# Folding a tile's 512 sums to 128 by one VectorE reduction in place of two GpSimd additions

## The edit

One `tensor_reduce` on VectorE for each tile reads the 512 sums as 128 x 4 and writes the 128 of `cur2`. GpSimd's two additions a tile are gone, and so are the last tile's two on VectorE and the buffer `folded`. `part` has three buffers in place of two, and the reduction and `add_tile` follow a tile by two tiles in place of three.

```diff
-ADD_AT, ADD_LAG = 3, 3
+ADD_AT, ADD_LAG = 3, 2
+PARTS = 3
...
-        part = sb("part", [P, 2, GROUP * UNITS])
-        folded = sb("folded", [P, 2 * UNITS])
+        part = sb("part", [P, PARTS, GROUP * UNITS])
...
-                total = part[:, tile % 2, :]
+                total = part[:, tile % PARTS, :]
                 if i == 0:
-                    wait(pool, folds_done, 2 * (tile - 2) + 1)
+                    wait(pool, folds_done, tile - PARTS + 1)
...
-            def fold(tile, i):
-
-                if i == 0:
-                    wait(pool, folds_done, 2 * tile)
-                    pool.wait_ge(sums_done, sums_before(tile + 1))
-                    nc.gpsimd.tensor_tensor(folded[:], part[:, tile % 2, 0:2 * UNITS], part[:, tile % 2, 2 * UNITS:],
-                                            ALU.add).then_inc(folds_done, 1)
-                else:
-                    pool.wait_ge(folds_done, 2 * tile + 1)
-                    wait(pool, acc2_added, tile - 1)
-                    nc.gpsimd.tensor_tensor(cur2[:, tile % 2, :], folded[:, 0:UNITS], folded[:, UNITS:],
-                                            ALU.add).then_inc(folds_done, 1)
...
                     add_product(tile, i)
-                    if tile > 0 and i < 2:
-                        fold(tile - 1, i)
...
+            def fold(tile):
+
+                dve.wait_ge(sums_done, sums_before(tile + 1) if tile < LAST_TILE else sums_before(tile) + LAST_ADDS)
+                wait(dve, acc2_added, tile - 1)
+                nc.vector.tensor_reduce(cur2[:, tile % 2, :],
+                                        part[:, tile % PARTS, :].rearrange("p (h u) -> p u h", u=UNITS), AX,
+                                        ALU.add).then_inc(folds_done, 1)
...
-                    dve.wait_ge(folds_done, 2 * (tile + 1))
+                    dve.wait_ge(folds_done, tile + 1)
...
-            def fold_last():
-
-                added = part[:, LAST_TILE % 2, :]
-                dve.wait_ge(sums_done, sums_before(LAST_TILE) + LAST_ADDS)
-                dve.wait_ge(folds_done, 2 * LAST_TILE)
-                nc.vector.tensor_tensor(folded[:], added[:, 0:2 * UNITS], added[:, 2 * UNITS:],
-                                        ALU.add).then_inc(last_folded, 1)
-                dve.wait_ge(last_folded, 1)
-                nc.vector.tensor_tensor(cur2[:, LAST_TILE % 2, :], folded[:, 0:UNITS], folded[:, UNITS:],
-                                        ALU.add).then_inc(last_folded, 1)
...
                     if k == ADD_AT and tile >= ADD_LAG:
+                        fold(tile - ADD_LAG)
                         add_tile(tile - ADD_LAG)
...
             for tile in range(ALL_TILES - ADD_LAG, LAST_TILE - 1):
+                fold(tile)
                 add_tile(tile)
-            fold_last()
+            fold(LAST_TILE - 1)
+            fold(LAST_TILE)
             add_tile(LAST_TILE - 1)
             add_tile(LAST_TILE)
...
-                pe.wait_ge(last_folded, 2)
+                pe.wait_ge(folds_done, ALL_TILES)
```

More of the change, by code:

```diff
@@ L300, in build_program @@
         folds_done = sem("folds_done")
-        last_folded = sem("last_folded")
         last_summed = sem("last_summed")
@@ L462, in add_up @@
                     add_product(tile, i)
-                    if tile > 0 and i < 2:
-                        fold(tile - 1, i)
             def add_up_last():
-                for i in range(2):
-                    fold(LAST_TILE - 1, i)
                 for i in range(LAST_ADDS):
```

## What the kernel has to compute

```python
e = jnp.stack([tbl_f[ids[:, f]] for f in range(32)], axis=1)      # (1024, 32, 32)
x0 = prev = e
for W in (filter_0, filter_1):          # (1, 32*32, 128), (1, 32*128, 128)
    z = jnp.einsum('bhd,bmd->bhmd', x0, prev).reshape(b, h * m, d)
    prev = relu(jnp.einsum('bpd,pn->bnd', z, W[0]))
    outs.append(prev)
z = jnp.sum(jnp.concatenate(outs, axis=1), axis=-1)               # (1024, 256)
h = jnp.concatenate([z, dense_ctx], axis=1)
h = jnp.maximum(h @ W_top1 + b_top1, 0.0)
h = jnp.maximum(h @ W_top2 + b_top2, 0.0)
y = h @ W_top3
```

## The kernel as it stood

| what | us |
|---|---|
| time, median of 3 runs (lowest to highest) | 278.07 (277.84 to 278.32) |
| the profiled execution: its own time | 278.07 |
| its span, slowest core (all cores) | 276.3 (269.2 to 276.3) |
| TensorE matmuls busy | 246.8 (89%) |
| VectorE busy | 197.8 (72%) |
| ScalarE busy | 172.6 (62%) |
| GpSimd busy | 215.9 (78%) |

### Its profile

The page is one execution under the profiler, slowest core; times in us unless marked ns, Lnnn a source line. Parts: engine busy times, 40 slices in busy tenths (PEclk is TensorE's granted clock), DMA queues, the critical chain, the costliest instruction groups (busy, mean ns, idle before and its releaser), DMA issues.

```text
span 276.3 us, 3918 instructions; the slowest of 8 cores (269.2 to 276.3 us)
## 1 busy us (share of the span) xinstructions
PE 246.8 (89%) x990; PEld 181.1 (66%) x990; DVE 197.8 (72%) x590; ACT 172.6 (62%) x600; POOL 215.9 (78%) x209
## 2 busy tenths in 40 slices
PE   7374986994999989997999799989998999999997
PEld 6252764582766866765668466767676767888885
DVE  0344839738955998399957996599739983969971
ACT  1232780473565974786559565787489747998642
POOL 2771687385879899997999798879787996989840
PEclk9978695998699999999999999999999999999999
DMA  4572773775681760481028301460000000000000
GB/s 135 104 207 46 83 107 47 86 85 185 74 123 37 86 112 21 47 121 42 4 37 133 59 2 10 82 132 0 1 0 2 1 0 1 0 4 1 0 2 0
DMA packets 11185, 15.34 MB, mean 56 GB/s; under 512 B 2329, under 2 KB 4906, under 8 KB 11162
## 3 DMA queue, kind: packets, MB, share of 16 engines
q1 hardware_dynamic: 9850, 13.97, 30.7%
q0 software_dynamic: 1024, 0.53, 1.9%
q10 hardware_dynamic: 288, 0.59, 0.8%
HBM read 14.16 MB, written 0.92 MB: 55 GB/s over the span
## 4 chain that ended last, share of the span: by engine, by line
PE 57%; DMA 12%; DVE 10%; issue 8%; SPq 7%; ACT 4%; POOL 1%; DVEq 0%; POOLq 0%
PE mix L802 16%; PE mix L804 14%; PE mix L803 14%; PE layer_ps L782 8%; DVE prod L663 7%; DMA window<-fields_scratch 6%; ACT prod L522 4%; DMA fields_scratch<-land 3%; SPq L395 2%; DVE pairs L620 2%; SPq L389 2%; DMA ids_sb<-in_ids_t 2%; PE mix L842 1%; DVE cur_lo L638 1%; SPq L400 1%
## 5 line engine op out<-in xcount | busy, mean ns | idle before, releaser
L522 ACT ACTIVATE prod<-mix,x 128x128 f32<-128x128 f32 x560 | 155.6, 381 | 74.1 <-PE mix L804 72.4
L663 DVE SCALAR_TENSOR_TENSOR prod<-mix,x,prod 128x128 f32<-128x128 f32 x464 | 127.5, 338 | 42.6 <-PE mix L804 24.7
L802 PE MATMUL mix<-w_hi,cur_hi 128*128 128x512 f32 x256 | 117.1, 458 | 12.0 <-DVE prod L663 11.1
L804 PE MATMUL mix<-w_hi,cur_lo 128*128 128x512 f32 x256 | 102.3, 400 | 0.0
L803 PE MATMUL mix<-w_lo,cur_hi 128*128 128x512 f32 x256 | 102.2, 399 | 0.0
L802 PEld LDWEIGHTS mix<-w_hi,cur_hi 128*128 128x128 f32 x256 | 49.6, 194 | 40.0 <-DVE prod L663 18.1
L803 PEld LDWEIGHTS mix<-w_lo,cur_hi 128*128 128x128 f32 x256 | 49.7, 194 | 15.2 <-issue 6.8
L804 PEld LDWEIGHTS mix<-w_hi,cur_lo 128*128 128x128 f32 x256 | 49.3, 193 | 11.1
L439 POOL TENSOR_TENSOR part<-part,prod 128x512 f32<-128x512 f32 x43 | 55.1, 1281 | 0.7 <-ACT prod L522 0.6
L439 POOL TENSOR_TENSOR part<-prod 128x512 f32<-128x512 f32 x32 | 41.3, 1291 | 15.0 <-ACT prod L522 14.4
L443 POOL TENSOR_TENSOR part<-part,prod 128x512 f32<-128x512 f32 x31 | 41.9, 1351 | 12.0 <-DVE prod L663 9.4
(11 more groups left out here) (59 smaller groups left out, 99.0 us busy)
## 6 DMA issues: line engine op xcount, KB each, us to landing
window<-fields_scratch SPq DMA_DIRECT2D x28, 256.0 KB, 9.6
prod<-in_w SPq DMA_DIRECT2D x7, 256.0 KB
base<-fields_scratch SPq DMA_DIRECT2D x7, 256.0 KB, 6.2
top<-in_top SPq DMA_DIRECT2D x2, 512.0 KB, 9.1
fields_scratch<-land SPq DMA_DIRECT2D x14, 64.0 KB
land<-in_table,idx POOLq DMA_INDIRECT x32, 4.8
fold_b<-in_fold_b ACTq DMA_DIRECT2D x1, 320.0 KB
fold_a<-in_fold_a SPq DMA_DIRECT2D x1, 320.0 KB
```

Source lines behind the costliest of these rows:

```text
L522: op = nc.scalar.activation(prod[:, tile % PROD_TILES, i, cols], mix[(n * STEPS + s) % MIX_BANKS][:, cols], ACT.Copy, scale=x0[:, n, j, h: ...
L663: nc.vector.scalar_tensor_tensor(so_far, mix[(n * STEPS + s) % MIX_BANKS][:, cols], x0[:, n, j, h:h + 1], so_far, ALU.mult, ALU.add).then_ ...
L802: nc.tensor.matmul(bank[:], hi, w1_hi[:, cols], start=True, stop=False)
L804: nc.tensor.matmul(bank[:], lo, w1_hi[:, cols], start=False, stop=True).then_inc(mix_done, 1)
```

## Forecast, written ahead of the run

TensorE, busy 246.8 us, was taken to set the end, waiting in the second layer for VectorE's multiply-adds. A net +0.3 us in each of seven slabs, +2 us, on 278.1 us gave 280.0 us, between 276.5 and 283.0.

## Measured

New time over old: 1.0389, so slower.

The changed kernel takes 288.7 us (287.77 to 289.81), against 277.95 us for the kernel before in the same measurement: a ratio of 1.0389, with an interval of 1.0349 to 1.043. It is slower by 10.7 us where about 2 us were forecast.

A forecast was written before the change was run, and what follows sets the result against it.

The forecast's parts named there:

- the sum: Whole kernel: 278.1 us before plus 2 us, from +0.3 us in each of seven slabs, gives 280 us.
- 0.3 us there: Around each slab's pairs products: +0.67 us for a queued reduction, less 0.4 us from a shorter product; seven slabs, +2 us.
- each of the 32 reductions at 668 ns: VectorE: priced from the reduction of cur1; 21.4 us, less 0.7 us, takes its busy time from 197.8 to about 218 us.
- 0.4 us for one product in each slab: VectorE's 2.45 us pairs product, run beside a GpSimd folding addition, estimated 0.4 us shorter once the fold is gone.
- The forecast's case for a faster kernel: Products on VectorE shorten with GpSimd a fifth less busy, winning perhaps 12 us; 274.5 us; chance of faster 0.29.
- half of 8 us of waits: Steady stretch: half of TensorE's 8 us of waits goes, in the strongest way to a faster kernel, 274.5 us.
- nothing moves at the end: End: last fold over at 267.25 us, its matmul began at 268.52 us, more than the 0.6 us two reductions add.
- one reduction more stands ahead of late multiply-adds: VectorE's queue in each slab: +0.67 us before multiply-adds that TensorE's next matmul waits 1.98 us for; chance of slower 0.57.

## Review

### Why the prediction was wrong

The forecast was 280.0 us (276.5 to 283.0), and the kernel took 288.7 us, a ratio of 1.0389 to the kernel before. A slab is 32 steps of the second layer on TensorE, four tiles of eight; a group is the tiles whose results are added up in one accumulator, mostly those of a slab.

**The main cause is the wait that the earlier add forces, and the sum had no term for it.** The forecast said that the change costs time only where VectorE is behind, around the products of pairs of each slab, and put 0.3 us there. The change moves VectorE's add of a tile from three tiles behind to two. The first add of each group must wait for TensorE's sum of the group before; with a lag of two it stands at VectorE's step 19 of a slab, and that sum ahead of TensorE's step 26. The changed kernel shows 8.7 us of such waits in 8 places, where the kernel before had none. With the add alone put back to three tiles behind, and all 32 reductions left on VectorE, the kernel took 280.06 us, a ratio of 1.0099: 2.9 of the 3.9 points, about 8 us, are back. The kernel before with nothing changed but this lag took 284.01 us, a ratio of 1.0252. With the changed kernel's lag left at two and TensorE's sum put ahead of step 18 the wait fell to 0.3 us and the ratio to 1.0151. The prediction argued from the work that moves between engines and never set the add's new place against the program of the engine it waits for. Both numbers, 26 for the sum and 3 for the lag, stood in the code. The wait shows most in the second slab, where there are two of the eight: 32.6 us, against 29.7 with the add three tiles behind and 28.9 in the kernel before.

**The length of the reduction was taken from a row with another stride.** The forecast priced each of the 32 reductions at 668 ns, after a reduction of as many inputs that reads neighbouring numbers. The new one reads its four inputs 512 bytes apart and takes 1063 ns, 33.9 us in all in place of 21.4. With neighbouring reads, and the same number of results, it took 674 ns. The Trainium skill (SBUF — State Buffer, Door 1: The DMA port swizzle) states that successive accesses within one 16-byte line go at full speed and that each move to a new line is penalised; the trace agrees, at 1063 against 674 ns. In the changed kernel the neighbouring reads gained only 1.8 us (286.1 us, ratio 1.0323); with the add three tiles behind they took the ratio from 1.0099 to 0.9944, 4.3 us. In neither pair did they shorten the fourth to seventh slab. So 12.4 us less work of VectorE was worth about a third of that at most, mostly at the end of the program.

**That the products of pairs get shorter was right, and it was priced too low.** The forecast had 0.4 us for one product in each slab, the one of 2.45 us, and named one folding addition beside it; both folds of a tile ran beside it:

```profile
151.65 0.74 POOL L450 TENSOR_TENSOR folded<-part 128x256 f32<-128x256 f32 x1
151.74 2.45 DVE L620 TENSOR_TENSOR pairs<-window,base 128x512 f32<-128x512 f32 x1
152.35 1.29 POOL L439 TENSOR_TENSOR part<-part,prod 128x512 f32<-128x512 f32 x1
...
153.60 0.90 POOL L455 TENSOR_TENSOR cur<-folded 128x128 f32<-128x128 f32 x1
```

VectorE's products went from 1308 to 843 ns in the mean (28 of them) and the small ones from 1270 to 708 ns (7), 17 us of busy time together: 36.6 - 23.5 and 8.9 - 5.0. The forecast's case for a faster kernel had 12 us for this (and half of 8 us of waits, which is 274.1 us and not the 274.5 it gave). In the time it shows in the third and fourth slab, which went from 30.9 and 30.7 to 29.7 us, and to 29.3 with the add three tiles behind. The Trainium skill (SBUF — State Buffer, SBUF: two separate sides) describes a pair of ports that an operation of VectorE with two SBUF inputs and one of GpSimd that reads SBUF hold in turn, each for its whole length. The shorter products with GpSimd busy for 177.9 us in place of 215.9 agree with that. But a part of the gain comes from when they run: with the folds still on GpSimd and the add two tiles behind the products took 1064 ns, and with the folds gone, the add three tiles behind and short reductions 1052 ns.

**That nothing moves at the end was wrong.** The forecast gave the two reductions at the end 0.6 us more than the fold they replace, inside a gap of 1.3 us before the matmul that reads the result. VectorE came to them 1.7 us later, counted from TensorE's last matmul of the second layer (2.94 us behind it in place of 1.28), and they took 1.95 us; TensorE waited 1.38 us. On cores 2, 4 and 6 its granted clock then fell from 1.00 to 0.5, the lower of its two levels, for some microseconds. What follows the last matmul of the second layer took 11.1 us before; now it took 12.8 or 12.9 us where the clock stayed, and 14.2, 14.3 and 15.5 us where it fell. So the end costs at least 1.7 us on every core and up to 4.5 on one, and the three cores whose clock fell are those with the longest spans. With the add put back to three tiles behind, this stays. With then only the last two reductions made short the ratio went from 1.0099 to 1.0058, 1.1 us.

**The direction was right, its main reason was not.** The forecast had slower by 2 us because one reduction more stands ahead of late multiply-adds. With the add three tiles behind and the reductions reading neighbouring numbers, the kernel with 32 reductions on VectorE took 275.9 us, a ratio of 0.9944: at the 668 ns that the forecast assumed, the move from GpSimd gains 1.6 us, and the forecast's own sum would have had the wrong sign. Nor was the cost 0.3 us in every slab: with the add three tiles behind and either length of the reduction, the third and fourth slab are 1.3 to 1.8 us shorter than before and the sixth and seventh 0.9 us longer. With the add three tiles behind and the real reductions the kernel took 280.06 us, the forecast's number, but by luck: the reductions are longer than it assumed and the products shorter, two errors of opposite sign.

### What to carry to other kernels

When a change moves an instruction within one engine's order, list every semaphore it waits on and find where the other engine signals it, step against step; a lag of two in place of three cost 7.0 us here with no work added. Ask in which stage a saving can reach the end: 12.4 us less reduction gained 1.8 us with the forced wait and 4.3 us without, nothing of it in the fourth to seventh of eight slabs, and most of it behind the last one, where the engine that finishes waits for the last reduction. Price an instruction from a row of the same stride, not only of the same size.

### What the runs showed of the hardware

- VectorE's `tensor_reduce` of 128x512 to 128x128 took 1063 ns with inputs 512 bytes apart and 674 ns with neighbouring ones; to 128x16, with neighbours, 676 ns. The stride sets its length here, the number of results does not.
- VectorE's product of two 128x512 inputs took 0.67 us at its shortest and 2.45 us beside three additions of GpSimd.
- Near the end TensorE waits for the last reduction after matmuls in a nearly unbroken row, the same time on all eight cores of a kernel, and then its granted clock fell to 0.5 on some: with a wait of 1.4 us on three cores of eight in the changed kernel and on seven with TensorE's sum put ahead of step 18, with 1.5 to 1.6 us on four (the add three tiles behind), with 0.9 us on two, and with under 0.5 us or none on no core. One execution of each kernel was traced, so the counts are no rates.
- In the changed kernel the matmuls and waits behind the second layer took 12.8 or 12.9 us on the five cores at 1.00, and 14.2 to 15.5 us on the three whose clock fell: 1.4 us more on two and 2.7 us more on one.
